# TensorE's step of a graph network kernel in another order

## The diff under test

TensorE's list of a step becomes: the turned rows, first products and messages of step i + 1; both halves' self sums of step i; the turn of the gathered rows of step i + 2 (before: i + 1); both halves' one-hot sums of step i. The first products take the rounded parts of both halves ahead of the rest parts, and wait for `mrest_made` and `act_made` of the step before. The lists of ScalarE and VectorE are put in an order that goes with it, ScalarE's normalisation in layer 1 is cut 1 + 3 + 2 instead of 2 + 2 + 2, and the residual is loaded by halves, with loads of rows issued further ahead.

```diff
                 def node_first_products(i, slot):
 
+                    if exists(i, 1):
+                        pe.wait_ge(L["act_made"], i)
                     for s in range(HALVES):
                         pe.wait_ge(L["xh_made"], i * HALVES + s + 1)
-                        for w, k in ((0, 0), (1, 0), (0, 1)):
-                            if k == 1:
-                                pe.wait_ge(L["xl_made"], i * HALVES + s + 1)
...
+                        for w in range(2):
+                            nc.tensor.matmul(ps_u[:, s, 0:SUB], wl_part[:, n, w, :],
+                                             x_part[:, slot, 0, s * SUB:(s + 1) * SUB], start=(w == 0), stop=False)
+                    for s in range(HALVES):
+                        pe.wait_ge(L["xl_made"], i * HALVES + s + 1)
+                        last = nc.tensor.matmul(ps_u[:, s, 0:SUB], wl_part[:, n, 0, :],
+                                                x_part[:, slot, 1, s * SUB:(s + 1) * SUB], start=False, stop=True)
                     last.then_inc(L["u_ps"], 1)
...
-                def step(i, slot):
-                    turn_edges(i + 1, 1 - slot)
+                def step(i, slot, ahead=True):
...
                     if exists(i, 1):
                         turn_nodes(i + 1, 1 - slot)
-                        node_sums(i, slot, 0)
-                    edge_sums(i, slot, 0)
                     edge_first_products(i + 1, 1 - slot)
                     node_first_products(i + 1, 1 - slot)
...
                     message_products(i + 1, 1 - slot)
                     if exists(i, 1):
+                        node_sums(i, slot, 0)
                         node_sums(i, slot, 1)
+                        if ahead:
+                            turn_edges(i + 2, slot)
+                    edge_sums(i, slot, 0)
                     edge_sums(i, slot, 1)
...
-                def step(i, slot):
-                    copy_edges(i + 1, 1 - slot)
+                def step(i, slot, ahead=True):
                     if exists(i, 1):
                         round_nodes(i + 1, 1 - slot)
+                    relu_messages(i + 1, 1 - slot)
+                    if n == 0 and exists(i, 1):
+                        relu_out(i - 1, 1 - slot, 1)
+                    elif n == 1 and exists(i, 2):
+                        normalise(i - 2, slot, 0, 1)
+                    relu_nodes(i + 1, 1 - slot)
+                    round_messages(i + 1, 1 - slot)
+                    if n == 1 and exists(i, 2):
+                        normalise(i - 2, slot, 1, 4)
+                    if exists(i, 1):
+                        root_of(i - 1, 1 - slot)
+                    if ahead:
+                        copy_edges(i + 2, slot)
                     if n == 0:
-                        if exists(i, 1):
-                            root_of(i - 1, 1 - slot)
                         relu_out(i, slot, 0)
                     elif exists(i, 2):
-                        normalise(i - 2, slot, 1)
-                    relu_messages(i + 1, 1 - slot)
-                    if n == 1 and exists(i, 2):
-                        normalise(i - 2, slot, 2)
-                    if n == 1 and exists(i, 1):
-                        root_of(i - 1, 1 - slot)
-                    round_messages(i + 1, 1 - slot)
-                    relu_nodes(i + 1, 1 - slot)
-                    if n == 0:
-                        relu_out(i, slot, 1)
-                    elif exists(i, 1):
-                        normalise(i - 1, 1 - slot, 0)
+                        normalise(i - 2, slot, 4, 6)
...
                     if exists(i, 1):
                         if n == 0:
+                            square_sums(i - 1, 1 - slot, 0)
+                        else:
+                            residual(i - 1, 1 - slot, 0)
+                        turn(i + 1, 1 - slot)
+                    place(i + 1, 1 - slot)
+                    if n == 0:
+                        between(i)
+                    if exists(i, 1):
+                        if n == 0:
                             square_sums(i - 1, 1 - slot, 1)
                             floor(i - 1, 1 - slot)
                         else:
                             residual(i - 1, 1 - slot, 1)
+                            variances(i - 1, 1 - slot)
+                    messages(i + 1, 1 - slot)
                     if exists(i, 1):
-                        turn(i + 1, 1 - slot)
...
+                        inverse_root(i - 1, 1 - slot)
+                        if n == 0:
                             normalise(i - 1, 1 - slot)
-                        between(i)
-                        square_sums(i, slot, 0)
-                        messages(i + 1, 1 - slot)
...
+                        else:
                             shift_of(i - 1, 1 - slot)
-                        messages(i + 1, 1 - slot)
```

More of the change, by code:

```diff
@@ L250, in layer @@
             L.sems["x_loaded"] = [sem(f"x_loaded_{n}_{s}") for s in range(2)]
-            L.sems["res_loaded"] = [sem(f"res_loaded_{n}_{s}") for s in range(2)]
+            L.sems["res_loaded"] = [sem(f"res_loaded_{n}_{s}_{h}") for s in range(2 * n) for h in range(HALVES)]
             L.sems["rows_gathered"] = [sem(f"rows_gathered_{n}_{s}") for s in range(2)]
@@ L335, in _ @@
             for L in layers:
+                lag = 2 + L.n
                 if L.n == 1:
@@ L339, in _, with load_residual @@
                     sp.wait_ge(layers[0]["stored"][1], loads(LAST - 1))
-                def load_residual(i, slot):
+                def load_residual(i, slot, s):
                     if exists(i, 2):
-                        sp.wait_ge(L["z1_added"], i - 1)
-                    sp.dma_start(res_in[:, slot, :, :], rows_of(x, i)).then_inc(L["res_loaded"][slot], 16)
+                        sp.wait_ge(L["z_read"][s], i - 1)
+                    sp.dma_start(res_in[:, slot, s, :], rows_of(x, i)[:, s, :]).then_inc(L["res_loaded"][2 * slot + s], 16)
                 def store(i, slot):
@@ L353, in store @@
                                  ).then_inc(L["stored"][slot], 16)
-                def step(i, slot):
-                    if exists(i, 2):
-                        load(L, i, slot)
+                def step(i, slot, ahead=True):
                     if L.n == 1 and exists(i, 1):
[L359 to L367, removed]
+                        load_residual(i + 1, 1 - slot, 0)
+                    if ahead:
+                        load(L, i + 3, 1 - slot)
+                    if exists(i, lag):
+                        store(i - lag, (slot + lag) % 2)
+                    if L.n == 1 and exists(i, 1):
+                        load_residual(i + 1, 1 - slot, 1)
+                if L.n == 1:
+                    for i in range(2):
+                        for s in range(HALVES):
+                            load_residual(i, i, s)
+                load(L, 2, 0)
+                for i in range(4):
+                    step(i, i % 2)
+                with sp.Fori(4, LAST - 4, 2) as i:
                     step(i, 0)
                     step(i + 1, 1)
[L370 to L373, removed]
+                for i in range(LAST - 4, LAST):
+                    step(i, i % 2, ahead=i + 3 <= LAST)
                 if L.n == 0:
@@ L379, in _ @@
                     load(layers[1], 1, 1)
-                for i in (LAST - 2, LAST - 1, LAST):
+                for i in range(LAST - lag, STEPS):
                     store(i, i % 2)
@@ L553, in edge_first_products @@
                     pe.wait_ge(L["gt_made"], i + 1)
+                    if exists(i, 1):
+                        pe.wait_ge(L["mrest_made"], i)
                     pre = ps_e[:, 0:HALVES * SLOTS]
@@ L559, in node_first_products @@
                 def node_first_products(i, slot):
+                    if exists(i, 1):
+                        pe.wait_ge(L["act_made"], i)
                     for s in range(HALVES):
                         pe.wait_ge(L["xh_made"], i * HALVES + s + 1)
-                        for w, k in ((0, 0), (1, 0), (0, 1)):
-                            if k == 1:
-                                pe.wait_ge(L["xl_made"], i * HALVES + s + 1)
-                            last = nc.tensor.matmul(ps_u[:, s, 0:SUB], wl_part[:, n, w, :],
-                                                    x_part[:, slot, k, s * SUB:(s + 1) * SUB],
-                                                    start=(w + k == 0), stop=(k == 1))
+                        for w in range(2):
+                            nc.tensor.matmul(ps_u[:, s, 0:SUB], wl_part[:, n, w, :],
+                                             x_part[:, slot, 0, s * SUB:(s + 1) * SUB], start=(w == 0), stop=False)
+                    for s in range(HALVES):
+                        pe.wait_ge(L["xl_made"], i * HALVES + s + 1)
+                        last = nc.tensor.matmul(ps_u[:, s, 0:SUB], wl_part[:, n, 0, :],
+                                                x_part[:, slot, 1, s * SUB:(s + 1) * SUB], start=False, stop=True)
```

(87 more changed lines are left out.)

## The computation

```python
def _edgeconv(x, src, dst, wa, ba, g, be, rm, rv, wb, bb):
    x_i = x[dst]
    x_j = x[src]
    m = jnp.concatenate([x_i, x_j - x_i], axis=-1)
    m = jax.nn.relu(m @ wa.T + ba)
    m = (m - rm) * (g * jax.lax.rsqrt(rv + BN_EPS)) + be
    m = m @ wb.T + bb
    return jax.ops.segment_sum(m, dst, num_segments=x.shape[0])
...
h = _edgeconv(x, src, dst, w1a, b1a, g1, be1, rm1, rv1, w1b, b1b)
h = jax.nn.relu(h)
h = h / jnp.maximum(jnp.linalg.norm(h, axis=-1, keepdims=True), NORM_EPS)
h = _edgeconv(h, src, dst, w2a, b2a, g2, be2, rm2, rv2, w2b, b2b)
out = _layernorm(x + h, axis=-1)
```

## The kernel as it stood

| what | value |
|---|---|
| time, median of 3 runs (lowest to highest) | 1667.66 us (1666.87 to 1670.04) |
| the profiled execution: its time, its span | 1667.57 us, 1665.7 us |
| busy share of the span: TensorE, VectorE, ScalarE, GpSimd | 95%, 90%, 74%, 61% |
| share of TensorE in the chain that ended last | 90% |
| weight loads of L574 that waited, put down to "issue" | 42.5 us, 255 times |

### Its profile

The page is one execution under the profiler, slowest core; times in us unless marked ns, Lnnn a source line. Parts: engine busy times, 40 slices in busy tenths (PEclk is TensorE's granted clock), DMA queues, the critical chain, the costliest instruction groups (busy, mean ns, idle before and its releaser), DMA issues.

```text
span 1665.7 us, 47075 instructions
## 1 busy us (share of the span) xinstructions
PE 1590.3 (95%) x14502; PEld 1507.1 (90%) x14502; DVE 1494.7 (90%) x6587; ACT 1227.9 (74%) x2884; POOL 1021.3 (61%) x1071
## 2 busy tenths in 40 slices
PE   1899999999999999999979999999999999999995
PEld 1799999999999999999969999999999999999995
DVE  6698989999999998999849999999999999999996
ACT  0466666666666666666638888888888888888886
POOL 2677666666666666666536666666666666666661
PEclk9999999999999999999989999999999999999998
DMA  2565555555555555555537777777777777777774
GB/s 51 157 193 177 175 172 173 176 175 175 177 177 176 176 170 176 174 176 176 165 121 229 240 241 239 239 240 242 240 242 240 243 240 242 236 245 240 241 241 136
DMA packets 215908, 330.93 MB, mean 199 GB/s; under 512 B 30030, under 2 KB 198224, under 8 KB 215847
## 3 DMA queue, kind: packets, MB, share of 16 engines
q1 hardware_dynamic: 181671, 259.50, 47.1%
q0 software_dynamic: 34176, 70.80, 15.9%
HBM read 227.17 MB, written 103.02 MB: 198 GB/s over the span
## 4 chain that ended last, share of the span: by engine, by line
PE 90%; DMA 2%; POOL 2%; DVE 2%; issue 2%; SPq 1%; ACT 0%; DVEq 0%; POOLq 0%
PE ps_z L592 20%; PE ps_u L566 16%; PE ps_z L602 15%; PE ps_x L547 10%; PE ps_e L555 7%; PE ps_g L539 7%; PE ps_e L577 7%; PE ps_e L556 7%; PE ps_e L574 2%; POOL gathered L453 2%; DMA x_in<-in_x_dram 1%; DMA gathered<-h_dram,edge_idx 1%; DVE packed L895 0%; DVE found L890 0%; ACT y_out L751 0%
## 5 line engine op out<-in xcount | busy, mean ns | idle before, releaser
L453 POOL DMA_INDIRECT gathered<-in_x_dram,edge_idx x524 | 514.2, 981 | 295.5 <-issue 136.8
L453 POOL DMA_INDIRECT gathered<-h_dram,edge_idx x524 | 495.2, 945 | 308.0 <-PE ps_g L539 152.2
L592 PE MATMUL ps_z<-wp,act_t 128*128 128x128 f32 x3144 | 438.1, 276 | 0.5 <-ACT act_t L729 0.3
L592 PEld LDWEIGHTS ps_z<-wp,act_t 128*128 128x128 f32 x3144 | 393.8, 192 | 1.3 <-ACT act_t L729 1.1
L566 PE MATMUL ps_u<-x_part,wl_part 128*128 128x384 f32 x1572 | 369.1, 370 | 5.5 <-DVE x_part L1047 3.7
L602 PE MATMUL ps_z<-msg_part,onehot 128*128 128x128 bf16 x4716 | 349.2, 219 | 3.7 <-DVE msg_part L1067 3.7
L751 ACT ACTIVATE y_out<-y_sum,shift,rinv 128x128 f32<-128x128 f32 x786 | 343.9, 493 | 0.9 <-DVE shift L1126 0.9
L602 PEld LDWEIGHTS ps_z<-msg_part,onehot 128*128 128x128 bf16 x4716 | 308.2, 98 | 11.0 <-DVE onehot L1055 4.4
L566 PEld LDWEIGHTS ps_u<-x_part,wl_part 128*128 128x128 f32 x1572 | 283.0, 189 | 20.5 <-DVE x_part L1047 4.5
L1047 DVE TENSOR_TENSOR x_part<-ps_x,x_part 128x384 fp32r<-128x384 f32 x524 | 264.3, 546 | 7.6 <-ACT x_part L711 7.6
L711 ACT ACTIVATE x_part<-ps_x 128x384 fp32r<-128x384 f32 x524 | 227.9, 493 | 27.7 <-PE ps_x L547 27.5
(11 more groups left out here) (127 smaller groups left out, 2071.9 us busy)
## 6 DMA issues: line engine op xcount, KB each, us to landing
x_in<-in_x_dram SPq DMA_DIRECT2D x131, 384.0 KB
h_dram<-y_out SPq DMA_DIRECT2D x131, 384.0 KB, 2.5
x_in<-h_dram SPq DMA_DIRECT2D x131, 384.0 KB, 4.7
res_in<-in_x_dram SPq DMA_DIRECT2D x131, 384.0 KB
out_dram<-y_out SPq DMA_DIRECT2D x131, 384.0 KB, 3.0
gathered<-in_x_dram,edge_idx POOLq DMA_INDIRECT x524
gathered<-h_dram,edge_idx POOLq DMA_INDIRECT x524
all_src_i<-in_src_dram SPq DMA_DIRECT2D x1, 488.3 KB
```

Source lines behind the costliest of these rows:

```text
L453: nc.gpsimd.indirect_dma_start(out=gathered[:, slot, k, :], out_offset=None, in_=IN[L.n], in_offset=bass.IndirectOffsetOnAxis(ap=edge_idx[ ...
L592: nc.tensor.matmul(ps_z[0:PN, s, t * C:(t + 1) * C], act_t[:, slot, at:at + PN], wp[:, n, :], start=(t == 0), stop=False)
```

## On the chip

New time over old: 1.0222, so slower.

The changed kernel takes 1704.82 us (median of 4 runs, 1703.43 to 1708.15) against 1668.08 us before in the same comparison: ratio 1.0222, 95% interval 1.0204 to 1.0240, so 2.2% slower. The profiled execution's span went from 1665.7 to 1702.3 us.

A forecast was written before the change was run, and what follows sets the result against it. The prediction took TensorE (5.98 us a step) as the bound before, and a 6.2 to 6.35 us loop through the other engines after in layer 0. Adding 25 us there and 0 to 10 in layer 1 to 1667.7, it forecast 1694 (1645 to 1712).

The forecast's parts named there:

- TensorE's own work stays near 5.98 us a step: Both layers: TensorE, the bound before the change, was expected to keep repeating its step in about 5.98 us.
- The other way out that was named: Both layers: handovers overlap, the loop fits the step and the 42.5 us hole closes: about 1625 us; chance of faster 0.25.
- A lap of one step through ScalarE and VectorE binds layer 0: Layer 0: the loop through the other engines takes 6.2 to 6.35 us against 5.98, costing say 25 us.
- the sum of four durations: Layer 0's lap: relu 0.90, messages 1.44, normalisation 0.96 and squares about 0.73 us, counted within 5.43 us.
- Layer 1 closes the same loop and loses 0 to 10 us: Layer 1: same loop with a residual half instead of the normalisation, about 6.0 us a step, 0 to 10 us more.
- The total of 1694 us: Whole kernel: predicted time after the change, slower, with a range of 1645 to 1712 us.
- the highest of the three chances: Whole kernel: slower by over 0.2% had 0.63, against faster by over 0.2% 0.25 and within 0.2% 0.12.

## Afterwards

### Why the prediction was right in direction and size, and wrong in its parts

The measured outcome is 2.2% slower (1704.8 against 1668.1 us), and its main cause is that the other engines' lists, not TensorE's order, became the bound: in layer 0 a lap through ScalarE and VectorE (a chain of waits that leads from one step back to the same instruction of the next), in layer 1 VectorE's own looped list. TensorE waited 55.6 us in 201 places for VectorE's turn of the next rows (which makes the part that rounding left), a wait that the kernel before hardly had (4.5 us in 2 places). With ScalarE's rounding of the messages put back ahead of its relu in layer 0, VectorE's steps of layer 1 written out without a loop and one small copy moved, the same order of the matmuls took 1666.9 us, level with the kernel before in the same runs (ratio 0.9992, 0.9975 to 1.0009).

- **"TensorE's own work stays near 5.98 us a step": right.** Freed of the other engines it repeats its step in 5.94 us, against 5.98 before. The other way out that was named, the late start of the weight loads ahead of the message products going away (42.5 us before), did not bring the time down: the hole shrank to 2.0 us in this kernel, with TensorE waiting for the turn just ahead of it instead. With the wait for the turn taken away in both layers (by reading the rounded part a second time, which leaves out the product with what rounding left) it came back, 41.9 us in 255 places, while layer 0 ran at least as fast as before (777.2 against 781.7 us from its first normalisation to its last). Whether it can be closed in another way was not tested.
- **"A lap of one step through ScalarE and VectorE binds layer 0": right in mechanism, too large in size.** With the messages rounded ahead of the relu, and nothing else changed, layer 0 fell from 793.5 to 782.0 us between its normalisations (781.7 before) and the kernel to 1690.5 us. The lap was put at 6.2 to 6.35 us; in the trace laps of 5.95 and 6.21 us take turns. The term that was mis-sized is the sum of four durations. The relu and the normalisation were counted with their full length, 0.90 and 0.96 us, but the next instruction started 0.80 and 0.87 us after them. The messages and a half's squares were taken from the kernel before as 1.44 and about 0.73 us, and took 1.33 and 0.64 us here. Those four are 0.39 us in the shorter lap; in the longer one, with messages of 1.55 us and a normalisation of 0.92, only 0.12. Layer 0 lost 16.3 us counted from its first message product to its last (11.8 us between its normalisations, which stand later in their step now), not 25.
- **"Layer 1 closes the same loop and loses 0 to 10 us": this step failed.** From its first message product to its last it lost 17.0 us (19.3 between the first and last of VectorE's shifts, one a step), and not through that loop: in the steady stretch from 1000 to 1500 us VectorE shows no wait for another engine. Its own list had become as long as a step. In the kernel before it had 16.8 us of waiting for ScalarE in 500 us as slack. In the new order the jump back of its loop of four steps stands behind a 0.18 us instruction and shows as 0.48 us of idle every fourth step (9.6 us in 500), and a register instruction of the loop holds the messages back by 0.08 us in every step. Freeing TensorE from the turn left layer 1 at 794.8 us between its shifts (795.0 in the changed kernel); writing VectorE's steps out, with the same work in the same order, brought it to 768.3 us. The variances also follow straight on their statistics now, a pause of 12.7 us in 500, but the written-out list reached TensorE's rate with this pause still in it.
- **The total of 1694 us** came near 1704.8 partly by luck: the loss forecast for layer 0 was too large and that for layer 1 too small. (The terms themselves, 25 and 0 to 10 us on 1667.7, add up to 1693 to 1703.) Slower at the highest of the three chances was borne out, but only half of the reason given for it.

What stays open: writing the list out removes the jump and the register instructions together, so their shares (0.14 and 0.08 us a step, from start to start) are read from the traces and not from a run of each. The longer spans of the add ahead of the root (291 ns on average in the changed kernel, 181 written out) are no cost by themselves: with the wait for the turn taken away they were 177 ns, and layer 1 was as slow. The 3.2 us lost outside the two layers and the 5.2 us that layer 0 still lost with its messages rounded first were not taken apart.

### What to carry to other kernels

When one engine is full and another is at 94%, reordering the first means counting two things in the second: the lap from one step to the next through all engines, from start to start of neighbours, and the second engine's own list, with its jump back, its register instructions and its waits for itself. What the jump cost here went with what stood ahead of it. In the kernel before it stood behind a 0.41 us instruction, and the next one started 0.44 us after that, against 0.33 us in steps without a jump; in the changed kernel it stood behind a 0.18 us instruction and left 0.48 us of idle. A new wait in the bound engine's row names the last link only: here one row (55.6 us) had a different cause in each layer, and freeing it cured one layer and moved the other's wait on to the self sums.

### What the hardware showed that was not expected

- The jump back of VectorE's loop showed as 0.48 us of idle (32 times, 15.1 us in the kernel after). From its first register instruction to the next VectorE instruction it took some 0.6 us there, and some 0.5 us in the kernel before, where a longer instruction covered most of it. The Trainium skill, "Advanced Engine Details and Errata", section "Control Flow Timing", has about 51 ns for a plain branch and about 108 ns for a compare-and-branch. The record of the compare-and-branch is 56 ns here, and the idle is longer than both figures together: the measured gap is the one to count with.
- Weight loads that start 0.16 us late behind the node products look like a stall that can be won. They were there, 255 times and 41.9 us, in a run whose layer 0 was the fastest of all (777.2 us between its normalisations), and nearly gone (7 times, 2.0 us) in the slowest kernel, where TensorE waited for VectorE just ahead of them. A wait further on does not remove them: in layer 1 of the first of these two runs TensorE was held up at the self sums (11.1 us from 1000 to 1500 us), and they were there 81 times. So the absence of this hole says nothing good by itself.
